# Linear attention's key-value product in 32-column blocks of the array, on one Trainium2 core

## The chip, the cores and the metric

The kernel runs on one core of one Trainium2 chip. The metric is the device time of one execution in microseconds. Times of several executions are given as their median; the profile is of one further execution, with a time of its own.

## What is computed

The program is one perceiver block on a sequence of 512 tokens of width 512: cross attention over 8192 context rows, then a linear attention over the 512 tokens, then a gated mixture of experts with a short convolution. The change lies in the linear attention, whose core is, with 16 heads of 32 columns each:

```python
q = relu(rmsnorm(q, qn_w)); k = relu(rmsnorm(k, kn_w))      # split into 16 heads of 32
kv = jnp.einsum('bhnd,bhne->bhde', k, v)                     # one 32 x 32 matrix per head
out = jnp.einsum('bhnd,bhde->bhne', q, kv)
k_sum = k.sum(axis=2)
normalizer = jnp.einsum('bhnd,bhd->bhn', q, k_sum) + EPS_DEN
out = out / normalizer[..., None]
```

## The kernel before

The kernel is written engine by engine: each engine has one function whose statements run in the order in which they stand, and engines wait for each other with semaphores. No scheduler reorders anything. The main part, 64 key tiles of cross attention, runs to about 388 us. What follows is a chain of stages with far less work each: the output projection of cross attention with a layer norm, the projections to keys, values and queries, the linear attention, its output projection with the next layer norm, and the experts.

**Tiles.** The 512 tokens are four tiles of 128 (index `t`, `TT` = 4). The 512 columns are four chunks of 128 (index `c`, `C` = 4); a chunk holds `HG` = 4 heads of `DH` = 32 columns. `ks` holds the keys after norm and relu, `[128 tokens, t, 512]`. `vs` holds the values, `[128 tokens, t, chunk, VW]` with `VW` = 132: 128 value columns and, behind them, four columns of ones (written once by GpSimd, L574), which make the sum over the keys come out of the same product. All are plain fp32, not the split pairs of fp32r that the rest of the kernel works with.

**The key-value product** (TensorE, L1655). For each token tile `t` and chunk `c` one matmul takes 128 key columns as the stationary operand and the 132 columns of `vs` as the moving one, and sums over `t` into PSUM bank `KV_BANKS[c]`. The result is 128 x 132: all key columns of the chunk against all value columns of the chunk, so also the products of one head's keys with another's values, which aren't wanted. There are 16 such instructions; the profile shows each as two passes, with a weight load ahead of each, since the operands are fp32.

**The mask** (VectorE, L1240). When chunk `c` is complete (`kv_psum`), VectorE multiplies its 128 x 132 result by `kvmask`, which has ones on the four 32 x 32 diagonal blocks and at the one ones-column of each head, and zeros elsewhere, and writes `kv[:, c, :]` to SBUF (`kv_ready`). GpSimd makes the mask early in the program, with nine memsets (L523, L529, L532).

**The query product** (TensorE, L1665, function `linear`). For each token tile one matmul per chunk takes the queries `qrT` against `kv[:, c, :]`, 132 moving columns: 128 output columns and four normalizers. VectorE adds the epsilon to the normalizers (L1245), inverts them (L1248) and scales the outputs (L1251) into `heads`, which TensorE transposes (L1395) for the output projection.

**Order around it.** On TensorE the values of tile 2 and 3 are projected last, the key-value product follows at once, and then `linear(0)` to `linear(2)`. Ahead of tile `t` of the product TensorE waits for `k_ready` (VectorE's relu, L1200) and `v_ready` (ScalarE's copy of the value projection from PSUM into `vs`, L807). `linear(0)` waits for `kv_ready` chunk by chunk. GpSimd meanwhile splits expert weights (L579, L581), and waits for the query product only at L598.

Of the kernel before, what the change touches and what calls it, by code (L numbers as in the profile page):

```python
# [11 lines left out]
P = 128  # L12
# [24 lines left out]
VW = P + HG  # L37
# [8 lines left out]
E = 8  # L46
# [25 lines left out]
def perceiver_block(nc, x, ctx_t, ctx_n, wq_t, wk_in, wv_in, wo_t, wqkv_in, wout_in, pieces, cols_in, rows_in, out):  # L72
    with ExitStack() as stack:
# [94 lines left out]
        kvmask = at(172.5, "kvmask", [P, VW])  # L168
# [14 lines left out]
        vs = at(80, "vs", [P, TT, C, VW])  # L183
# [281 lines left out]
        def _(pool):  # L465
# [62 lines left out]
            for h in range(HG):  # L528
                pool.memset(kvmask[h * DH:(h + 1) * DH, h * DH:(h + 1) * DH], 1.0).then_inc(masks_ready, 1)  # L529
                made += 1  # L530
                pool.wait_ge(masks_ready, made)
                pool.memset(kvmask[h * DH:(h + 1) * DH, P + h:P + h + 1], 1.0).then_inc(masks_ready, 1)  # L532
                made += 1
                pool.wait_ge(masks_ready, made)
# [39 lines left out]
            pool.memset(vs[:, :, :, P:VW], 1.0).then_inc(pads_ready, 1)  # L574
# [52 lines left out]
        MASKS = 2 + 2 * HG + E - 1  # L627
# [7 lines left out]
        def _(act):  # L635
# [169 lines left out]
            def keep_v(t):  # L805
                act.wait_ge(v2_psum, t + 1)
                act.copy(vs[:, t, :, 0:P], bank[:, V_BANKS[t], :].rearrange("p (c k) -> p c k", c=C)).then_inc(v_ready, 1)  # L807
# [77 lines left out]
        def _(dve):  # L885
# [351 lines left out]
            for c in range(C):  # L1237

                dve.wait_ge(kv_psum, c + 1)
                dve.tensor_tensor(kv[:, c, :], bank[:, KV_BANKS[c], 0:VW], kvmask[:], ALU.mult).then_inc(kv_ready, 1)  # L1240

            for t in range(TT):
                dve.wait_ge(la_psum, t + 1)
                la = bank[:, LA_BANKS[t]:LA_BANKS[t] + 2, 0:2 * VW].rearrange("p b (g w) -> p b g w", g=2)
                dve.tensor_scalar(norm[:, t].rearrange("p (b g) h -> p b g h", b=2), la[:, :, :, P:VW], den_eps[:, t:t + 1], None,  # L1245
# [4 lines left out]
                for b in range(2):  # L1250
                    ins = dve.tensor_tensor(  # L1251
                        heads[:, t, b * 2 * P:(b + 1) * 2 * P].rearrange("p (g h e) -> p g h e", g=2, h=HG),
                        la[:, b, :, 0:P].rearrange("p g (h e) -> p g h e", h=HG),
                        rnorm[:, t, 2 * b:2 * b + 2, :].unsqueeze(3).to_broadcast([P, 2, HG, DH]), ALU.mult)
# [136 lines left out]
        def _(pe):  # L1391
# [259 lines left out]
            for t in range(TT):  # L1651
                pe.wait_ge(k_ready, t + 1)
                pe.wait_ge(v_ready, t + 1)
                for c in range(C):
                    ins = pe.matmul(bank[:, KV_BANKS[c], 0:VW], ks[:, t, c * P:(c + 1) * P], vs[:, t, c, :],  # L1655
                                    start=(t == 0), stop=(t == TT - 1))
# [180 lines left out]
```

## Time and profile before

| | |
|---|---|
| median of 3 runs | 533.45 us (532.47 to 534.0) |
| the profiled execution | 532.71 us, span 530.6 us |
| TensorE busy (matmuls) | 526.2 us, 99% of the span |
| VectorE, ScalarE, GpSimd busy | 68%, 46%, 37% |
| the key-value product on TensorE | 434.29 to 438.05 us |

The span runs from the first to the last instruction; 2.1 us of the execution's time lie outside it. The profile gives a matmul and its weight load as separate entries, PE and PEld. A matmul's entry begins when it is taken up and includes the way through the array, so entries of successive matmuls overlap, and what one costs in a row of equals is the distance between their starts, not the length of an entry. The chain of waits follows the work back from the last instruction to whatever released each step.

### The profile page before, as it was taken

How to read it: one execution, taken by the hardware profiler on the slowest of the kernel's cores; microseconds unless marked ns; L12 is line 12 of the kernel's file. 1: busy time of each engine (PE TensorE's matmuls, PEld its weight loads, DVE VectorE, ACT ScalarE, POOL GpSimd, SP SyncE). 2: the span in 40 equal slices, each digit the busy share in tenths (PEclk: the TensorE clock that was granted, in tenths of full speed). 3: DMA queues.
4: the chain of work that ended last, by engine and by line, in shares of the span. 5: the costliest groups of instructions: out<-in, count | busy, mean ns of one | idle time of the engine just before them, and what ended most of it. 6: DMA issues, size and time to landing. Idle time of an engine off the chain costs nothing.

```text
span 530.6 us, 6778 instructions
## 1 busy us (share of the span) xinstructions
PE 526.2 (99%) x2446; PEld 438.7 (83%) x2446; DVE 362.4 (68%) x624; ACT 243.7 (46%) x392; POOL 198.9 (37%) x134
## 2 busy tenths in 40 slices
PE   9999999999999999999999999999999999999997
PEld 8888888888888888888888888888888888888886
DVE  5573757867668685557878464999966358548747
ACT  5743434746444453545445444567365322552210
POOL 3727050331112212243145432547349939800000
PEclk9999999999999999999999999999999999999999
DMA  8821232332422242422322221243420404200002
GB/s 293 324 76 44 80 111 88 126 113 80 159 80 79 81 141 98 158 80 97 141 79 80 81 80 41 79 164 115 160 79 20 140 2 156 82 1 0 2 0 79
DMA packets 15152, 51.58 MB, mean 97 GB/s; under 512 B 1808, under 2 KB 2320, under 8 KB 14480
## 3 DMA queue, kind: packets, MB, share of 16 engines
q1 hardware_dynamic: 14976, 51.03, 27.0%
q8 instruction: 19, 0.31, 0.2%
q10 hardware_dynamic: 144, 0.13, 0.1%
q14 instruction: 13, 0.11, 0.1%
HBM read 50.11 MB, written 1.05 MB: 96 GB/s over the span
## 4 chain that ended last, share of the span: by engine, by line
PE 95%; DVE 2%; ACT 1%; DMA 1%; SPq 0%; issue 0%
PE bank L1405 26%; PE bank L1520 11%; PE bank L1531 11%; PE bank L1533 11%; PE bank L1521 11%; PE bank L1522 11%; PE bank L1532 11%; PE bank L1395 1%; DMA wo_raw<-wo_t 1%; PE bank L1655 1%; PE bank L1665 1%; DVE stats L897 0%; ACT xn L653 0%; DVE xT_l L913 0%; PE bank L1784 0%; DVE wv_l L923 0%
## 5 line engine op out<-in xcount | busy, mean ns | idle before, releaser
L558 POOL TENSOR_TENSOR cn_l<-raw_n,cn_h 128x1024 fp32r<-128x1024 f32 x32 | 77.7, 2428 | 197.3 <-ACT cn_h L719 197.3
L737 ACT COPY ring<-bank 128x512 f32<-128x512 f32 x64 | 37.7, 589 | 148.3 <-PE bank L1522 148.0
L1032 DVE TENSOR_TENSOR top<-top,bank 128x512 f32<-128x512 f32 x60 | 41.2, 686 | 88.6 <-ACT ring L737 88.5
L1520 PE MATMUL bank<-qk_h,ct_h 128*128 128x512 f32 x256 | 99.6, 389 | 0.0
L1522 PE MATMUL bank<-qk_h,ct_l 128*128 128x512 f32 x256 | 99.6, 389 | 0.0
L1521 PE MATMUL bank<-qk_l,ct_h 128*128 128x512 f32 x256 | 99.6, 389 | 0.0
L1531 PE MATMUL bank<-ph,cn_h 128*128 128x512 f32 x256 | 99.6, 389 | 0.0
L1532 PE MATMUL bank<-pl,cn_h 128*128 128x512 f32 x256 | 99.6, 389 | 0.0
L1533 PE MATMUL bank<-ph,cn_l 128*128 128x512 f32 x256 | 99.6, 389 | 0.0
L1533 PEld LDWEIGHTS bank<-ph,cn_l 128*128 128x128 f32 x256 | 48.1, 188 | 10.1
L1522 PEld LDWEIGHTS bank<-qk_h,ct_l 128*128 128x128 f32 x256 | 48.0, 188 | 10.1
L1520 PEld LDWEIGHTS bank<-qk_h,ct_h 128*128 128x128 f32 x256 | 48.1, 188 | 10.0
L1532 PEld LDWEIGHTS bank<-pl,cn_h 128*128 128x128 f32 x256 | 48.0, 188 | 10.0
L1521 PEld LDWEIGHTS bank<-qk_l,ct_h 128*128 128x128 f32 x256 | 48.1, 188 | 9.9
L1531 PEld LDWEIGHTS bank<-ph,cn_h 128*128 128x128 f32 x256 | 48.0, 188 | 9.8
L1078 DVE TENSOR_TENSOR ring<-ring,shift_b 128x512 f32<-128x512 f32 x64 | 56.0, 882 | 0.0
L744 ACT ACTIVATE ph<-ring 128x512 fp32r<-128x512 f32 x64 | 40.5, 634 | 17.7 <-PE bank L1533 9.2
L1087 DVE TENSOR_TENSOR pl<-bank,ph 128x512 fp32r<-128x512 f32 x64 | 43.7, 683 | 1.4 <-ACT bank L749 1.3
L1101 DVE TENSOR_TENSOR psum_keys<-psum_keys,bank 128x512 f32<-128x512 f32 x63 | 42.6, 676 | 0.1
L962 DVE TENSOR_TENSOR ct_l<-raw_t,ct_h 128x1024 fp32r<-128x1024 f32 x32 | 40.1, 1255 | 1.3 <-ACT ct_h L710 1.3
L749 ACT ACTIVATE bank<-ring 128x512 f32<-128x512 f32 x64 | 37.8, 591 | 1.3 <-DVE psum_keys L1101 1.3
L710 ACT CAST ct_h<-raw_t 128x1024 fp32r<-128x1024 f32 x32 | 33.4, 1044 | 0.0
(249 smaller groups left out, 860.6 us busy)
## 6 DMA issues: line engine op xcount, KB each, us to landing
raw_t<-ctx_t SPq DMA_DIRECT2D x32, 512.0 KB, 4.2
raw_n<-ctx_n SPq DMA_DIRECT2D x32, 512.0 KB, 3.3
piece_raw<-pieces SPq DMA_DIRECT2D x12, 512.0 KB, 3.3
xs<-x SPq DMA_DIRECT2D x4, 256.0 KB, 5.4
wq_raw<-wq_t SPq DMA_DIRECT2D x4, 256.0 KB, 6.2
wk_raw<-wk_in SPq DMA_DIRECT2D x1, 1024.0 KB, 8.0
w_k_raw<-wqkv_in SPq DMA_DIRECT2D x1, 1024.0 KB, 7.6
w_out_raw<-wout_in SPq DMA_DIRECT2D x1, 1024.0 KB, 5.4
```

The costliest lines, as they stand in the source:

```text
L558: pool.tensor_tensor(cn[p % CNB][1][:], raw_n[p % 2][:], cn[p % CNB][0][:].bitcast(F32), ALU.subtract).then_inc(cnl_ready, 1)
L1032: dve.tensor_tensor(top[:], top[:], bank[:, S_BANKS[i % 2], :], ALU.max).then_inc(max_done, 1)
L1078: dve.tensor_tensor(ring[:, q % RING, :], ring[:, q % RING, :], shift_b[q // SB % 2][:], ALU.subtract).then_inc(sub_done, 1)
L1087: dve.tensor_tensor(pl[q % PB][:], bank[:, p_bank(q), :], ph[q % PB][:].bitcast(F32), ALU.subtract).then_inc(pl_ready, 1)
L1101: dve.tensor_tensor(psum_keys[:], psum_keys[:], bank[:, p_bank(q), :], ALU.add).then_inc(den_done, 1)
L1405: ins = pe.matmul(bank[rows, dst, cols], a, b, start=(starts and c == 0 and k == 0), stop=(stops and c == n - 1 and k == 2))
L1520: pe.matmul(bank[:, dst, :], ct[i // 2 % 2][0][:, c, keys], qk[0][:, c, :], start=(c == 0), stop=False)
L1521: pe.matmul(bank[:, dst, :], ct[i // 2 % 2][0][:, c, keys], qk[1][:, c, :], start=False, stop=False)
L1522: ins = pe.matmul(bank[:, dst, :], ct[i // 2 % 2][1][:, c, keys], qk[0][:, c, :], start=False, stop=(c == C - 1))
L1531: pe.matmul(bank[:, c, :], keys[0][:, q % 2, d], ph[q % PB][:], start=first, stop=False)
L1532: pe.matmul(bank[:, c, :], keys[0][:, q % 2, d], pl[q % PB][:], start=False, stop=False)
L1533: return pe.matmul(bank[:, c, :], keys[1][:, q % 2, d], ph[q % PB][:], start=False, stop=final)
```

## The change

The product is now done head by head. For each token tile and each of the 16 heads one matmul takes the 32 key columns of that head as the stationary operand and 33 moving columns, that head's 32 values and one column of ones. It is placed on the 32 columns of the array, and so writes the 32 PSUM partitions, that belong to the head's place in its chunk (`tile_position=(0, h * DH)`). Four heads fill the 128 partitions of the same bank, 33 columns wide. The count of matmul instructions goes from 16 to 64. `kv_psum` is still raised once a chunk, by its fourth head.

VectorE's mask step now reads the 128 x 33 result four times over (a broadcast with stride zero) and multiplies by a mask of four groups of 33 columns, so that `kv[:, c, :]` again has 132 columns, now ordered as four heads of 32 and 1. The values `vs` are laid out as 16 groups of 33 columns, and the readers of the query product follow that layout. The mask needs four memsets for its ones in place of eight.

On TensorE, at the end of the value projection, the rows before and now (`vs,ks` is the key-value product, `kv,qrT` the query product, `w_v` the value projection, `ident,heads` a transpose):

```order
 L1405 MATMUL bank<-w_v_l,xT_h 128x512
 L1405 MATMUL bank<-w_v_h,xT_l 128x512
-L1655 MATMUL bank<-vs,ks 128x132 x16
-L1665 MATMUL bank<-kv,qrT 128x132 x12
+L1657 MATMUL bank<-vs,ks 32x33 x64
+L1668 MATMUL bank<-kv,qrT 128x132 x12
 L1395 MATMUL bank<-ident,heads 128x128 x4
-L1665 MATMUL bank<-kv,qrT 128x132 x4
+L1668 MATMUL bank<-kv,qrT 128x132 x4
 L1395 MATMUL bank<-ident,heads 128x128 x4
 L1405 MATMUL bank<-w_out_h,xT_h 128x512
```

Nothing else moved on TensorE: 16 matmuls of 128 x 132 became 64 of 32 x 33 in the same place. With the semaphores that each row waits for, the same place now is:

```order
L1657 MATMUL bank<-vs,ks 32x33 [waits k_ready,v_ready,squares_ready,pads_ready]
L1657 MATMUL bank<-vs,ks 32x33 x15
L1657 MATMUL bank<-vs,ks 32x33 [waits v_ready,k_ready]
L1657 MATMUL bank<-vs,ks 32x33 x15
L1657 MATMUL bank<-vs,ks 32x33 [waits v_ready,k_ready]
L1657 MATMUL bank<-vs,ks 32x33 x15
L1657 MATMUL bank<-vs,ks 32x33 [waits v_ready,k_ready]
L1657 MATMUL bank<-vs,ks 32x33 x15
L1668 MATMUL bank<-kv,qrT 128x132 [waits kv_ready,qrT_ready]
L1668 MATMUL bank<-kv,qrT 128x132 [waits kv_ready] x3
```

The waits are those of before: one pair ahead of each token tile, then one per chunk ahead of the query product; only the 3 instructions behind each tile's first have become 15.

The diff, with the layout lines that only follow from it left in:

```diff
-VW = P + HG
+HW = DH + 1
+VW = HG * HW
...
-        kvmask = at(172.5, "kvmask", [P, VW])
+        kvmask = at(172.5, "kvmask", [P, HG, HW])
...
-        vs = at(80, "vs", [P, TT, C, VW])
+        vs = at(80, "vs", [P, TT, C * HG, HW])
...
             for h in range(HG):
-                pool.memset(kvmask[h * DH:(h + 1) * DH, h * DH:(h + 1) * DH], 1.0).then_inc(masks_ready, 1)
-                made += 1
-                pool.wait_ge(masks_ready, made)
-                pool.memset(kvmask[h * DH:(h + 1) * DH, P + h:P + h + 1], 1.0).then_inc(masks_ready, 1)
+                pool.memset(kvmask[h * DH:(h + 1) * DH, h, :], 1.0).then_inc(masks_ready, 1)
...
-            pool.memset(vs[:, :, :, P:VW], 1.0).then_inc(pads_ready, 1)
+            pool.memset(vs[:, :, :, DH:HW], 1.0).then_inc(pads_ready, 1)
...
-                act.copy(vs[:, t, :, 0:P], bank[:, V_BANKS[t], :].rearrange("p (c k) -> p c k", c=C)).then_inc(v_ready, 1)
+                act.copy(vs[:, t, :, 0:DH], bank[:, V_BANKS[t], :].rearrange("p (n k) -> p n k", k=DH)).then_inc(v_ready, 1)
...
-                dve.tensor_tensor(kv[:, c, :], bank[:, KV_BANKS[c], 0:VW], kvmask[:], ALU.mult).then_inc(kv_ready, 1)
+                dve.tensor_tensor(kv[:, c, :].rearrange("p (h w) -> p h w", h=HG),
+                                  bank[:, KV_BANKS[c], 0:HW].unsqueeze(1).to_broadcast([P, HG, HW]), kvmask[:],
+                                  ALU.mult).then_inc(kv_ready, 1)
...
-                la = bank[:, LA_BANKS[t]:LA_BANKS[t] + 2, 0:2 * VW].rearrange("p b (g w) -> p b g w", g=2)
-                dve.tensor_scalar(norm[:, t].rearrange("p (b g) h -> p b g h", b=2), la[:, :, :, P:VW], den_eps[:, t:t + 1], None,
+                la = bank[:, LA_BANKS[t]:LA_BANKS[t] + 2, 0:2 * VW].rearrange("p b (g h w) -> p b g h w", g=2, h=HG)
+                dve.tensor_scalar(norm[:, t].rearrange("p (b g) h -> p b g h", b=2), la[:, :, :, :, DH], den_eps[:, t:t + 1], None,
...
-                        la[:, b, :, 0:P].rearrange("p g (h e) -> p g h e", h=HG),
+                        la[:, b, :, :, 0:DH],
...
-                    ins = pe.matmul(bank[:, KV_BANKS[c], 0:VW], ks[:, t, c * P:(c + 1) * P], vs[:, t, c, :],
-                                    start=(t == 0), stop=(t == TT - 1))
+                    for h in range(HG):
+                        n = c * HG + h
+                        ins = pe.matmul(bank[h * DH:(h + 1) * DH, KV_BANKS[c], 0:HW], ks[:, t, n * DH:(n + 1) * DH],
+                                        vs[:, t, n, :], start=(t == 0), stop=(t == TT - 1),
+                                        tile_position=(0, h * DH))
                     if t == TT - 1:
                         ins.then_inc(kv_psum, 1)
```

## Rows read from the trace of the kernel before

**Rows 1.** The page: busy time, granted clock by slices, chain by engine.

```profile
PE 526.2 (99%) x2446; PEld 438.7 (83%) x2446; DVE 362.4 (68%) x624; ACT 243.7 (46%) x392; POOL 198.9 (37%) x134
...
PEclk9999999999999999999999999999999999999999
...
PE 95%; DVE 2%; ACT 1%; DMA 1%; SPq 0%; issue 0%
```

**Rows 2.** The chain from 400 to 450 us: start, length, what.

```profile
407.23 27.22 PE bank L1405 x120
434.45 3.60 PE bank L1655 x32
438.05 2.84 PE bank L1665 x24
440.89 0.45 PE bank L1395 x4
441.34 0.02 issue
441.36 0.59 ACT xT_h L646
441.96 0.02 issue
441.98 0.70 DVE xT_l L913
```

**Rows 3.** Line L1655, loads and matmuls: ns min/median/max, first and last start, forms.

```profile
L1655 PEld LDWEIGHTS bank<-vs,ks x32: 187/190/190, 434.1 to 437.7; 128*128 128x128 f32 x32
L1655 PE MATMUL bank<-vs,ks x32: 273/276/276, 434.3 to 437.8; 128*128 128x132 f32 x32
```

**Rows 4.** The timeline from 433 to 444 us: start, length, engine, what.

```profile
434.29 3.76 PE L1655 MATMUL bank<-vs,ks 128*128 128x132 f32 x32
434.49 0.59 ACT L807 COPY vs<-bank 128x512 f32<-128x512 f32 x1 [2.13 <-PE bank L1405]
...
437.51 0.90 DVE L1240 TENSOR_TENSOR kv<-bank,kvmask 128x132 f32<-128x132 f32 x4 [4.19 <-PE bank L1655]
...
437.95 2.94 PE L1665 MATMUL bank<-kv,qrT 128*128 128x132 f32 x24
```

**Rows 5.** Weight loads of line L1705 by shape: count, busy, mean ns, idle before.

```profile
L1705 PEld LDWEIGHTS bank<-xT_h,wr 128*16 128x16 f32 x4 | 0.4, 96 | 0.4
```

**Rows 6.** The timeline at 473 us: the smallest matmuls and their loads.

```profile
473.24 0.32 PEld L1773 LDWEIGHTS bank<-ident,score_rows 16*128 16x128 f32 x4 [0.35 <-issue]
```

**Rows 7.** Line L1773: its loads and matmuls.

```profile
L1773 PEld LDWEIGHTS bank<-ident,score_rows x4: 133/136/138, 473.2 to 473.4; 16*128 16x128 f32 x4
L1773 PE MATMUL bank<-ident,score_rows x4: 207/208/230, 473.2 to 473.5; 16*128 16x16 f32 x4
```

**Rows 8.** Line L1484, 17.2 to 17.7 us: TensorE's queue at two successive waits.

```profile
L1484 PEldq EVENT_SEMAPHORE  x2: 51/51/51, 17.4 to 17.5; - x2
```

**Rows 9.** Line L1240, the mask step, in its tile's instructions.

```profile
L1240 DVE TENSOR_TENSOR kv<-bank,kvmask x4: 284/286/295, 437.5 to 438.1; 128x132 f32<-128x132 f32 x4
```

**Rows 10.** Stretches: length, busy time of the engines, granted clock, DMA.

```profile
434.29:438.05 3.76, 3.76 (x34) 3.69 (x33) 0.54 (x3) 0.59 (x1) 3.45 (x3) 1.00 0.02 4
438.05:442.82 4.77, 4.62 (x41) 4.41 (x41) 3.59 (x12) 0.70 (x2) 4.58 (x4) 1.00 0.42 128
```

**Rows 11.** GpSimd's timeline from 76 us and from 448 us.

```profile
77.57 0.09 POOL L532 MEMSET kvmask<- 32x1 f32 x1
77.72 1.07 POOL L536 MEMSET lower<- 128x1 f32 x7
94.32 2.40 POOL L558 TENSOR_TENSOR cn_l<-raw_n,cn_h 128x1024 fp32r<-128x1024 f32 x1 [15.53 <-ACT cn_h L719]
...
448.35 0.12 POOL L598 MEMSET xf<- 128x12 f32 x1
```

More of the change, by code:

```diff
@@ L626, in perceiver_block @@
         X2_BANKS = (4, 5, 6, 7)
-        MASKS = 2 + 2 * HG + E - 1
+        MASKS = 2 + HG + E - 1
         def p_bank(q):
```

## The prediction

> **What bounds the kernel now.** I read the page first, then the chain of waits in the stretch of the change, then the instructions of the changed line. On the page TensorE is busy for 99% of the span and makes 95% of the chain, at the full granted clock in every slice [rows 1]. So time on TensorE counts one for one unless something else is late. The chain from 400 to 450 us shows this for the place: 27.22 us of projections run straight into the key-value product, 3.60 us in 32 passes, and that into the query product, 2.84 us in 24 passes; then come a transpose, a step of ScalarE and one of VectorE, each released by the one before [rows 2]. All of it hangs on the product, and nothing there waits for an engine that the product doesn't feed. Whatever the 3.60 us become is therefore passed on in full to the end, with one exception: how soon the mask step lets the query product begin.
>
> A pass is a weight load of 128 columns (190 ns as an entry) and a matmul of 132 (276 ns) [rows 3]. 32 matmul entries fill 3.76 us [rows 4], so one pass follows the other after (3.76 - 0.276) / 31 = 0.112 us.
>
> **The change part by part.** *The product itself.* 16 instructions of two passes become 64 of two passes, if fp32 keeps its two passes at this shape: 128 passes, each with a load of 32 columns and a matmul of 33. The columns that stream through the array are the same in sum (128 x 33 = 32 x 132), and so are the loaded ones (128 x 32 = 32 x 128). If a quarter of the columns cost a quarter of the time, nothing would change. What decides is what a pass costs besides its columns, and whether passes on different columns of the array run beside each other.
>
> Matmul side: 0.112 us for 132 columns is 0.85 ns a column, so 33 columns take 28 ns. Load side: a load of 16 columns takes 96 ns [rows 5], one of 128 takes 190 [rows 3], so a column costs 94 / 112 = 0.84 ns and the fixed part of an entry is 82 ns, which overlaps the work ahead of it. 32 columns then take 27 ns. What comes on top is seen only at the smallest matmuls of the trace, four transposes with 16 moving columns and loads of 128: four loads in 0.32 us [rows 6], an entry being 136 ns [rows 7], so one pair follows the other after (0.32 - 0.136) / 3 = 61 ns. Of its load 136 - 82 = 54 ns are columns, which leaves 7 to 8 ns of hand-over between a load and the next. I take for the new pass the load's 27 ns plus 8 = 35 ns, over the matmul's 28. 128 x 35 ns = 4.48 us against 3.60: **+0.9 us**.
>
> The bounds of this term: from above the 61 ns of the small pair as it stands, if it is a cost per pair and not one of its 128 loaded columns: 128 x 61 = 7.8 us, +4.2. From below, passes that run beside each other on different columns of the array, which the trace never shows since every matmul there uses all columns. The two passes of one head use the same columns and stand next to each other, so side by side each pair of passes costs at least about one pass: 64 x 35 = 2.24 us, -1.4. If even that overlapped, the instruction stream would limit: TensorE's queue went past two successive waits with twelve matmuls between them in under 0.2 us [rows 8], some 14 ns a pair or less.
>
> *A page against the change.* The Trainium skill, "TensorEngine Tiling (Array Packing)", Instruction Overhead, warns not to take the tiling factor from a dimension that is already small, since a matmul of one column takes as long as one of 60. By the estimate from that page's 60 cycles at the full clock, 25 ns a matmul, the sum stays near zero (128 x 25 = 3.2 us); no run here shows that figure yet. The same page, Key Properties, says that a change of tiling mode drains TensorE; by the estimate of a drain as an entry less its streaming (276 - 112 = 164 ns) twice, the sum would be 0.3 us more.
>
> *The mask step.* The mask step reads 33 columns four times where it read 132; it has the same 132 elements a partition, and I leave it at 286 ns [rows 9]. Four steps take 0.90 us [rows 4], 0.2 us a chunk. At 35 ns a pass a chunk of the last tile takes 8 x 35 = 0.28 us, more than VectorE needs. The first mask step begins when the first chunk is complete; it starts now at 437.51 and the query product at 437.95 [rows 4], while TensorE still streams its last passes. Afterwards the three last chunks take 0.84 us, and the way from a chunk's last pass to the query product, now 437.95 less the start of the 26th pass (434.29 + 25 x 0.112 = 437.09), is 0.86 us, 0.78 with the shorter stream. It is covered as before. For the last chunk the cover is the first three chunks of the query product, 6 x 0.112 = 0.67 us; the mask step and its way are the same 0.78 less one slot. So I cost it at nothing; if the cover fails, it costs about 0.1 us.
>
> *The values' copy.* ScalarE ends the last copy into `vs` at 434.49 + 0.59 = 435.08 [rows 4]. Its output now has 16 groups of 33 columns; the count is the same. The fourth tile is reached at 434.29 + 96 x 0.035 = 437.7, so it hides. *GpSimd.* Four memsets fewer save about 0.4 us at 77 us, where GpSimd then stands idle for 15.53 us [rows 11]: nothing. Its wait for the query product (L598) is passed at 448.35, long after that product [rows 11]; 4 us of delay would just reach it, and the expert pieces behind it aren't late on the chain. *VectorE's later readers* take the same counts with another stride: nothing.
>
> *Sum.* +0.9 us on the profiled execution's own 532.71 (span 530.6, and 2.1 around it) gives 533.6. That execution lies 0.74 under the median of the three runs; I add half of that, since neither is the better centre: **534.0 us**.
>
> **The rivals.** *A pair has a price of its own (slower).* If load and matmul of a small pass follow each other without overlap, as the 61 ns of the small pairs can also be read, the product takes 7.8 us and ends 4.2 us later: 537.3. From 41 ns a pass (1.6 us more in 128) this is slower beyond the noise. For it: the only small pairs that the trace has cost just that [rows 6]. Against it: their loads have 128 columns, and 54 ns of them are accounted for by columns; and the queue was passed at 14 ns a pair elsewhere [rows 8]. The Trainium skill, "TensorE: Matmul & The Clock Gate", section "Wait — 56ns, not 53.3ns?", gives about 25 ns as the least distance of two matmuls, and about 62 ns for each where firmware decodes them. By the second the rival would hold (128 x 62 = 7.9 us by estimate); rows 8 speak against that.
>
> *Heads side by side (faster).* If passes of different heads run beside each other, TensorE needs 2.24 us or less. The first three tiles are done at 434.29 + 96 x 0.0175 = 435.97, the first chunk's last pass starts at 436.09, and the query product 0.78 us later at 436.87 in place of 437.95: -1.1 us, or 532.0. The mask step has become the bound, so the gain stops short of TensorE's 1.4. With passes that cost almost nothing the fourth tile waits for the values at 435.08, and the query product begins at about 435.98: -2.0, or 531.1. The Trainium skill, "TensorEngine Tiling (Array Packing)", Theoretical Speedup, allows up to 4x for 32 columns; by it the product alone would take 0.9 us by estimate. Against the full gain: the two passes of one head share their columns, and a queue that starts matmuls in order lets the next head begin only after the second pass has begun.
>
> *The placement does nothing.* If the 32 columns are used one head after another, that is my forecast.
>
> **How the numbers follow.** Chances: about 35 ns a pass, 0.38, 534.0; side by side with two passes in series, 0.22, 532.0; nearly free passes, 0.10, 531.1; a price per pair near 61 ns, 0.27, 537.3; worse, 0.03. A measurement of this kernel can tell some 0.3% (1.6 us) from no change. The first case lies within that, and most of the second (0.17 of 0.22, the rest faster): faster 0.15, same 0.55, slower 0.30. The range reaches from just under the second case, 531.8, to just over the fourth, 537.7; outside are the nearly free passes and the worst.
>
> **What would show it.** In the profile of the changed kernel, 128 entries of the product, with starts 30 to 37 ns apart, and a query product that begins right behind them at about 438.8. The slower rival shows as starts 55 to 65 ns apart; the faster one as starts under 20 ns apart on average, with TensorE idle ahead of the query product, released by the mask step. The forecast would be wrong too if the count of passes isn't 128, or if the granted clock, 1.00 in this stretch and the next [rows 10], fell to the lower of its two levels, 1.2 GHz, while only a quarter of the array is at work: the query product's passes would then double as well, 24 x 0.112 = 2.7 us more.

## The result and the profile after

The changed kernel takes 530.88 us (median of 5 runs, 530.65 to 531.3) against 533.45 for the kernel before (5 runs, 532.47 to 534.0): a ratio of 0.9957, interval 0.9946 to 0.9968, so 2.6 us faster by the medians. (Ratio and interval are worked out from all runs, so here and in the table below the ratio need not equal the quotient of the two medians.) The forecast was 534.0, with a range from 531.8 to 537.7: the time lies below it, on the side of the rival *Heads side by side*. The profiled execution took 530.95 us with a span of 529.1.

The page of the changed kernel, as in [rows 1]: busy time and the chain by engine.

```profile
PE 524.3 (99%) x2542; PEld 436.5 (82%) x2542; DVE 362.2 (68%) x624; ACT 243.7 (46%) x392; POOL 198.4 (38%) x130
...
PE 97%; DVE 1%; ACT 1%; issue 0%; POOL 0%; POOLq 0%
```

TensorE has 96 matmul entries more (2542 against 2446): 128 passes in place of 32, as counted. Its busy time fell by 1.9 us. The chain from 400 to 450 us, as in [rows 2], shows where:

```profile
407.51 27.21 PE bank L1405 x120
434.72 1.21 PE bank L1657 x106
435.93 0.03 issue
435.96 0.31 DVE kv L1238
436.26 0.14 issue
436.40 2.94 PE bank L1668 x24
439.34 0.45 PE bank L1395 x4
```

The projections are the same 27.2 us. The key-value product, 3.60 us of chain before, is 1.21 now, and a piece that wasn't there before stands behind it: 0.31 us of VectorE's mask step with some issue, which TensorE waits for. The timeline of the same place, as in [rows 4] (start, length, engine, what, and the idle time before it):

```profile
434.33 0.39 PE L1405 MATMUL bank<-w_v_h,xT_l 128*128 128x512 f32 x1
434.65 1.25 PEld L1657 LDWEIGHTS bank<-vs,ks 128*32 128x32 f32 x128 [0.35 <-issue]
434.65 1.37 PE L1657 MATMUL bank<-vs,ks 128*32 128x33 f32 x128
434.76 0.60 ACT L805 COPY vs<-bank 128x512 f32<-128x512 f32 x1 [2.12 <-PE bank L1405]
435.96 0.90 DVE L1238 TENSOR_TENSOR kv<-bank,kvmask 128x132 f32<-128x132 f32 x4 [2.35 <-PE bank L1657]
436.37 2.77 PEld L1668 LDWEIGHTS bank<-kv,qrT 128*128 128x128 f32 x24 [0.46 <-issue]
436.40 2.94 PE L1668 MATMUL bank<-kv,qrT 128*128 128x132 f32 x24 [0.38 <-DVE kv L1238]
```

128 entries fill 1.37 us. One of them takes about 197 ns, which the line's own entries show beside those of [rows 3] (ns min/median/max, first and last start):

```profile
L1657 PEld LDWEIGHTS bank<-vs,ks x128: 106/109/114, 434.7 to 435.8; 128*32 128x32 f32 x128
L1657 PE MATMUL bank<-vs,ks x128: 190/197/218, 434.7 to 435.8; 128*32 128x33 f32 x128
```

So one pass follows the other after (1.37 - 0.197) / 127 = 9.2 ns, where 35 was forecast. The start of the row shows how. TensorE's timeline from 434.64 to 434.70 us:

```profile
434.65 0.24 PE L1657 MATMUL bank<-vs,ks 128*32 128x33 f32 x4
```

Four entries of 217 to 218 ns lie within 0.24 us, so they start about (0.24 - 0.218) / 3 = 7 ns apart. The mask step itself costs what it did in [rows 9], and TensorE waits for it 0.38 us, at the full clock, with the engines in the columns length, PE, PEld, DVE, ACT, POOL, granted clock and DMA:

```profile
434.65:436.02 1.37, 1.37 (x129) 1.25 (x128) 0.06 (x1) 0.60 (x1) 1.15 (x2) 1.00 0.00 0
436.02:436.40 0.38, 0.00 (x1) 0.03 (x1) 0.38 (x3) 0.00 (x0) 0.38 (x1) 1.00 0.00 0
```

**The account.** I measure from the start of the last matmul of the value projection (434.06 before, 434.33 after) to the start of the query product (437.95, 436.40): 3.89 us before, 2.07 after, 1.8 less. The passes, from the first start to the last, shrank from 3.485 to 1.17 us (-2.3). The way from that last values matmul to the first pass grew from 0.23 to 0.32 (+0.09), and the way from the last pass's start to the query product from 0.18 to 0.58 (+0.4). Behind it nothing changed: from the query product to the end are 92.7 us in both. The spans confirm the size over all runs: the median span is 530.9 before (66 runs, on the three chips of the experiments) and 529.1 after (11 runs), -1.8. The rest of the 2.6 lies outside the span. There the kernel before has 1.8 to 3.8 us (median 2.0 to 2.1 on each of the three chips) and the changed kernel 1.8 to 1.9. Of the experiments below, layout_only, with the matmuls of before, has 1.8 to 3.5, and every kernel with more matmuls has 1.7 to 1.9, narrow_full among them, which uses the whole array. So this part goes neither with the layout nor with the place on the array; why it differs no run shows. In this one profile the block also begins 0.27 us later than before, with the start of the program.

### The profile page after: what moved, and what is told of

Its sections match the earlier page's. It is cut to its first block, busy times and chain, and to the rows that moved or that the text cites. A ratio compares the mean times of both kernels' runs of the same rounds, so it can differ in the third digit from the quotient of the medians.

```text
span 529.1 us, 6966 instructions
## 1 busy us (share of the span) xinstructions
PE 524.3 (99%) x2542; PEld 436.5 (82%) x2542; DVE 362.2 (68%) x624; ACT 243.7 (46%) x392; POOL 198.4 (38%) x130
## 4 chain that ended last, share of the span: by engine, by line
PE 97%; DVE 1%; ACT 1%; issue 0%; POOL 0%; POOLq 0%
PE bank L1405 27%; PE bank L1520 11%; PE bank L1531 11%; PE bank L1533 11%; PE bank L1521 11%; PE bank L1522 11%; PE bank L1532 11%; PE bank L1395 1%; PE bank L1452 1%; PE bank L1416 1%; PE bank L1668 1%; PE bank L1430 1%; DVE xT_l L911 0%; PE bank L1787 0%; ACT xn L651 0%; DVE stats L895 0%
```

## The experiments

The theory after the result: passes on different columns of the array run beside each other, and also the second pass of a head doesn't hold the next head back; the gain ends at the mask step. The rivals: a narrow pass is cheap wherever it lies, or the new layout of values and mask does it. The table has each kernel's time, the ratio to the runs of the kernel before on the same chip (medians from 533.03 to 533.45) with its interval, the mean distance of pass starts, and the stretch of the account above, from the last values matmul to the query product. In chunk_major, chunk_major_waits and chunk_pairs the mean distance includes a wait for the values in the midst of the passes, of 0.33, 0.42 and 0.18 us. In waits_first and chunk_major TensorE also stops behind the first pass of the query product, which the stretch doesn't include.

| kernel | us (runs) | ratio | passes, ns apart | stretch, us |
|---|---|---|---|---|
| before | 533.45 (5) | 1 | 32, 112 | 3.89 |
| changed | 530.88 (5) | 0.9957 (0.9946 to 0.9968) | 128, 9.2 | 2.07 |
| changed, again | 531.01 (6) | 0.9951 (0.9935 to 0.9966) | 128, 9.2 | 2.07 |
| layout_only | 533.38 (12) | 1.0006 (0.9993 to 1.002) | 32, 112 | 3.89 |
| one_group | 533.19 (10) | 0.9998 (0.9989 to 1.0007) | 128, 32.0 | 4.50 |
| heads_outer | 532.43 (10) | 0.9976 (0.9965 to 0.9987) | 128, 20.2 | 3.52 |
| sixteen_in_a_row | 532.98 (8) | 0.999 (0.9979 to 1.0) | 128, 26.5 | 4.08 |
| two_heads | 531.28 (4) | 0.996 (0.9945 to 0.9976) | 64, 29.6 | 2.64 |
| narrow_full | 553.02 (2) | 1.0365 (1.034 to 1.039) | 128, 171 | 22.13 |
| chunk_major | 531.99 (11) | 0.997 (0.9959 to 0.998) | 128, 11.7 | 1.93 |
| waits_first | 531.65 (8) | 0.9974 (0.9964 to 0.9983) | 128, 8.7 | 1.99 |
| chunk_major_waits | 534.78 (5) | 1.0025 (1.0009 to 1.004) | 128, 12.4 | 4.86 |
| chunk_pairs | 530.57 (5) | 0.9954 (0.9941 to 0.9966) | 128, 10.8 | 1.81 |

All diffs are against the changed kernel, which ran once more as after_again:

> The changed kernel once more, as the companion of the next kernel and to see whether its gain over the kernel before is the 1.8 us that the trace accounts for (531.2 beside 533.0) or the 2.6 us between the first medians (530.5). Four column groups side by side explain 1.8 us; anything beyond would need a second cause.

The same kernel unaltered repeats its time within 0.13 us, and its passes are again 9.2 ns apart. Beside the kernel before on the same chip it is 2.3 us faster by the medians (531.01 and 533.27) and 1.8 by the median spans (529.2 and 531.0): the column groups explain the 1.8, and the part outside the span is again the rest.

**layout_only: everything but the placement.** The 16 wide matmuls of before, on the new layout; the mask step (not shown) reads 132 columns once, as before, and not 33 four times.

```diff
...
-                    for h in range(HG):
-                        n = c * HG + h
-                        ins = pe.matmul(bank[h * DH:(h + 1) * DH, KV_BANKS[c], 0:HW], ks[:, t, n * DH:(n + 1) * DH],
-                                        vs[:, t, n, :], start=(t == 0), stop=(t == TT - 1),
-                                        tile_position=(0, h * DH))
+                    ins = pe.matmul(bank[:, KV_BANKS[c], 0:VW], ks[:, t, c * P:(c + 1) * P],
+                                    vs[:, t, c * HG:(c + 1) * HG, :], start=(t == 0), stop=(t == TT - 1))
```

> All of the change but the placement: values in 16 groups of 33, the mask in four groups with four memsets fewer, and the product again as 16 matmuls of the full array with 132 columns. Theory A (four column groups of the array run side by side, and that is the gain) and theory B (a pass of 33 columns is cheap wherever it stands): the product takes 32 passes, 112 ns apart, 3.6 us, and the time is that of the kernel before, 533.4 us within 0.8. Theory C (the gain comes from layout, mask or GpSimd): about 531.

Its timeline has the product of before:

```profile
434.56 3.76 PE L1655 MATMUL bank<-vs,ks 128*128 128x132 f32 x32
```

3.76 us for 32 entries, as in [rows 4], a stretch of 3.89 us and a ratio of 1.0006. The layout of values and mask and the fewer memsets are worth nothing. The broadcast read of the mask step isn't in this kernel; it is in the next one, which gains nothing either, and its step takes 286 ns in the changed kernel as before. So the gain comes from the placed passes alone.

**one_group: the same 64 narrow matmuls, all on columns 0 to 31.** The results of a chunk's four heads stand side by side in the first 32 partitions, so the mask step, which still reads all 128, doesn't multiply the reference's product; sizes and counts are unchanged.

```diff
-                        ins = pe.matmul(bank[h * DH:(h + 1) * DH, KV_BANKS[c], 0:HW], ks[:, t, n * DH:(n + 1) * DH],
-                                        vs[:, t, n, :], start=(t == 0), stop=(t == TT - 1),
-                                        tile_position=(0, h * DH))
+                        ins = pe.matmul(bank[0:DH, KV_BANKS[c], h * HW:(h + 1) * HW], ks[:, t, n * DH:(n + 1) * DH],
+                                        vs[:, t, n, :], start=(t == 0 and h == 0), stop=(t == TT - 1 and h == HG - 1),
+                                        tile_position=(0, 0))
```

> All 64 matmuls on the same 32 columns of the array (the results of the four heads stand side by side in the first 32 partitions, so the mask step reads a product that isn't the reference's on the other 96). Theory A: passes follow each other by a load of 27 ns and 8 of hand-over, 35 ns, 128 of them 4.5 us; against the changed kernel 3.3 us more of product and 0.4 less of idle time behind it, about 533.8 us. Theory B: 128 passes 9 ns apart, 1.2 us, about 530.9.

Its timeline, and the query product right behind the last pass without a wait:

```profile
434.35 4.25 PE L1657 MATMUL bank<-vs,ks 128*32 128x33 f32 x128
438.53 0.72 PE L1668 MATMUL bank<-kv,qrT 128*128 128x132 f32 x4
```

With its median entry of 194 ns a pass follows the other after (4.25 - 0.194) / 127 = 32 ns. This is the forecast's case, run: 35 ns forecast, 32 measured, a stretch 0.6 us longer than before, a median span 0.5 us longer (531.4 against 530.9) and a time that can't be told from before, as the part outside the span is shorter. A narrow pass is not cheap by itself; four column groups make 32.0 / 9.2 = 3.5 times as many of them in the same time. (A group of columns writes 32 partitions of PSUM of its own; the runs don't tell the one from the other. Nor do they show what keeps four groups from 32.0 / 4 = 8.0 ns.) It also explains the four entries 7 ns apart in the changed kernel: one group takes a pass only every 32 ns, so four starts within about 20 ns must lie on four groups, and TensorE can't have waited there for the second pass of the first head, though that head's instruction stands ahead of the others.

**heads_outer and sixteen_in_a_row: longer rows on one column group.** The first exchanges the loops, so that 8 passes of one group (four chunks of two) stand in a row; the second takes two token tiles together, 16 in a row.

```diff
-                for c in range(C):
-                    for h in range(HG):
+                for h in range(HG):
+                    for c in range(C):
```

```diff
-            for t in range(TT):
-                pe.wait_ge(k_ready, t + 1)
-                pe.wait_ge(v_ready, t + 1)
-                for c in range(C):
-                    for h in range(HG):
+            for u in range(0, TT, 2):
+                pe.wait_ge(k_ready, u + 2)
+                pe.wait_ge(v_ready, u + 2)
+                for h in range(HG):
+                    for c in range(C):
+                        for t in (u, u + 1):
```

> The changed kernel with the two inner loops exchanged: the four chunks of head 0 first, then of head 1, and so on; eight passes in a row now stand on the same 32 columns. Theory A with matmuls taken up strictly in order: eight passes at 35 ns before the next column group can begin, 4.5 us for the product, and the chunks complete only at the end, about 534. Theory A with a queue that looks past a waiting instruction: between 9 and 35 ns a pass, 531 to 534. Theory B: 9 ns a pass, 1.2 us, 531.2 (the first chunk completes 0.2 us later).

> Heads outermost over two token tiles at a time: 16 passes in a row on the same 32 columns, where exchanging the loops gave eight. If TensorE finds work for other column groups only among the next instructions of its queue, and eight passes are near the edge of that, passes start 26 to 32 ns apart, the product takes 3.3 to 4.1 us and the time is 532.8 to 533.6. If the reach isn't limited, it stays at about 20 ns and 532.4.

The timelines of the two, heads_outer first:

```profile
434.47 2.76 PE L1657 MATMUL bank<-vs,ks 128*32 128x33 f32 x128
```

```profile
434.52 3.56 PE L1658 MATMUL bank<-vs,ks 128*32 128x33 f32 x128
```

With entries of about 0.2 us that is 20.2 and 26.5 ns a pass. Had TensorE to start matmuls in the order of the queue, each change of group would save no more than 32 - 7 = 25 ns, since only the next group's first pass could join the last of the row. There are 15 changes of group in the first kernel and 7 in the second. From the first start to the last, one_group takes 4.06 us and these two 2.56 and 3.36, so a change saves (4.06 - 2.56) / 15 = 0.10 us and (4.06 - 3.36) / 7 = 0.10 us, three passes of 32 ns in both. The single starts in the two traces show the same: 45 passes of heads_outer and 21 of sixteen_in_a_row, three at each change, begin within 8 ns of the pass before them, where in one_group no pass begins sooner than 29 ns after the last. A trace doesn't name the group of a pass, but an order kept strictly could give only one such start at each change. So TensorE starts some three passes of the next group while passes of this one still wait, and no more: of the gain over one group, rows of 8 keep (32.0 - 20.2) / (32.0 - 9.2) = 0.52 and rows of 16 only 0.24.

**two_heads: 64 columns, 66 moving.** Half as many matmuls, two column groups; the mask step (not shown) reads 66 columns twice.

```diff
...
-                    for h in range(HG):
-                        n = c * HG + h
-                        ins = pe.matmul(bank[h * DH:(h + 1) * DH, KV_BANKS[c], 0:HW], ks[:, t, n * DH:(n + 1) * DH],
-                                        vs[:, t, n, :], start=(t == 0), stop=(t == TT - 1),
-                                        tile_position=(0, h * DH))
+                    for j in range(2):
+                        n = c * HG + 2 * j
+                        ins = pe.matmul(bank[2 * j * DH:2 * (j + 1) * DH, KV_BANKS[c], 0:2 * HW],
+                                        ks[:, t, n * DH:(n + 2) * DH], vs[:, t, n:n + 2, :],
+                                        start=(t == 0), stop=(t == TT - 1), tile_position=(0, 2 * j * DH))
```

> Two heads at a time on 64 columns of the array, 66 moving columns: 32 matmuls, 64 passes. Theory A: a load of 64 columns takes 54 ns and 8 of hand-over, two groups side by side, so passes start 31 ns apart, 2.0 us for the product, 0.8 more than in the changed kernel, of which the idle time behind it takes up nothing: about 531.6 us. Theory B: 64 passes at 9 to 18 ns, 0.6 to 1.2 us, 530.4 to 530.9.

```profile
434.60 2.09 PE L1658 MATMUL bank<-vs,ks 128*64 128x66 f32 x64
436.93 0.46 PE L1669 MATMUL bank<-kv,qrT 128*128 128x132 f32 x2 [0.24 <-DVE kv L1238]
```

That is TensorE's timeline: (2.09 - 0.222) / 63 = 29.6 ns a pass, or 59 on each of the two groups, close to 66 x 0.85 = 56 by columns. The stretch is 2.64 us, between before and the changed kernel. So the gain grows with the number of groups, and a small matmul has no large price of its own.

**narrow_full: the 33 moving columns without the narrow load.** Every pass loads all 128 columns again; the mask step (not shown) reads 132 columns once, as before.

```diff
...
-                        ins = pe.matmul(bank[h * DH:(h + 1) * DH, KV_BANKS[c], 0:HW], ks[:, t, n * DH:(n + 1) * DH],
-                                        vs[:, t, n, :], start=(t == 0), stop=(t == TT - 1),
-                                        tile_position=(0, h * DH))
+                        ins = pe.matmul(bank[:, KV_BANKS[c], h * HW:(h + 1) * HW], ks[:, t, c * P:(c + 1) * P],
+                                        vs[:, t, c * HG + h, :], start=(t == 0 and h == 0), stop=(t == TT - 1 and h == HG - 1))
```

> The product on the full array with 33 moving columns: each of the 64 matmuls loads all 128 key columns of the chunk and moves one head's 33 (the mask then works on 132 columns, as before). It measures what a load of 128 costs when only 33 columns move behind it. If the load is the limit: 107 ns and 8 of hand-over, 115 ns a pass, 128 passes 14.7 us, 544.5 us. If loads are hidden and the moved columns count: 30 ns a pass, 3.9 us, 533.5.

The price was right and the time was not. Stretches of this kernel, with the granted clock as the third number from the end:

```profile
434.00:440.00 6.00, 6.00 (x54) 5.89 (x52) 0.00 (x0) 0.59 (x1) 5.13 (x4) 1.00 0.14 36
440.00:446.00 6.00, 6.00 (x32) 6.00 (x31) 0.00 (x0) 0.00 (x0) 5.85 (x4) 0.52 0.42 139
446.00:450.00 4.00, 4.00 (x21) 4.00 (x20) 0.00 (x0) 0.00 (x0) 2.46 (x2) 0.50 0.46 152
...
462.00:470.00 8.00, 7.85 (x44) 6.51 (x44) 6.55 (x18) 2.68 (x5) 6.88 (x5) 1.00 0.18 66
```

At the full clock a pass follows the other after 111 to 112 ns (by the starts of its entries): the load of 128 columns sets the distance, though only 33 columns move. Then the granted clock fell from 1.00 to 0.5, the 1.2 GHz level, and each pass took about twice as long. TensorE hadn't been idle for a moment; it had done nothing but full loads with few moving columns. So a pass is bound by its load where the load is wider than the stream, as the forecast had worked it out. At 111 ns throughout, 128 passes would have taken 14.2 us; they took 21.7, and these 7.5 us are the clock (the table's 171 ns is a mean over both levels). Behind the product the clock was still low: from the query product to the end are 94.9 us, 2.2 more than in the changed kernel.

**chunk_major: chunk by chunk, so that the mask step starts early.** All four tiles of one chunk, then the next; ScalarE's last copy is split into halves so that the first chunks needn't wait for all of it.

```diff
...
-            for t in range(TT):
-                pe.wait_ge(k_ready, t + 1)
-                pe.wait_ge(v_ready, t + 1)
-                for c in range(C):
+            pe.wait_ge(k_ready, TT)
+            pe.wait_ge(v_ready, TT - 1)
+            for c in range(C):
+                for t in range(TT):
+                    if t == TT - 1 and c % 2 == 0:
+                        pe.wait_ge(v_ready, TT + c // 2)
...
```

> The changed kernel with the product ordered chunk by chunk (all four token tiles of chunk 0, then of chunk 1, ...) and ScalarE's last copy of values in two halves, so that chunk 0 is complete as soon as the first half is there. If the mask step is what the query product now waits for, chunk 0 is complete 0.4 to 0.5 us earlier and the query product begins that much earlier: 0.4 us less than the changed kernel, 530.5 us. If TensorE waits for something else there (its queue, the change of placement), the query product begins as before and the time is the same, 530.9.

The chain of chunk_major:

```profile
435.28 1.15 PE bank L1659 x93
436.43 0.31 PE bank L1677
436.74 0.95 issue
437.69 2.75 PE bank L1677 x23
```

The query product does begin without waiting for VectorE, but after its first pass TensorE stands still for 0.95 us, and nothing that the profile shows releases it ("issue"). The kernel takes 1.0 us more than the changed one on the same chip (531.99 against 531.01). A new cost, then, and not in the mask step.

**waits_first: only the waits moved.** The passes stand as in the changed kernel.

```diff
+            pe.wait_ge(k_ready, TT)
+            pe.wait_ge(v_ready, TT - 1)
             for t in range(TT):
-                pe.wait_ge(k_ready, t + 1)
-                pe.wait_ge(v_ready, t + 1)
+                if t == TT - 1:
+                    pe.wait_ge(v_ready, TT)
```

> The changed kernel with nothing moved but waits: TensorE's queue waits for all four tiles of keys and three of values ahead of the product's first pass, where it waited tile by tile. They are all met 0.9 us before that pass begins, so the engine itself loses nothing. In the chunk-by-chunk kernel, which had these waits, TensorE stood for 1 us behind the first pass of the query product, and the fetch of 16 KB of its instructions that came 4.6 us ahead of the query product in the changed kernel came only 1.0 us ahead. Theory F (the queue, held at the early waits, fetches its next instructions too late for 256 instructions that are used up in 1.2 us): the fetch comes late here too and the same stop of about 1 us appears, 532 us. Rival O (that stop comes from the order of the passes or the halved copy): 530.9, no stop.

Its chain has such a stop too, again behind the first pass of the query product:

```profile
434.56 1.14 PE bank L1659 x109
435.70 0.03 issue
435.73 0.30 DVE kv L1238
436.03 0.14 issue
436.17 0.35 PE bank L1670
436.52 0.43 issue
436.95 2.75 PE bank L1670 x23
```

What the stopped kernels share shows in the DMA activity: a single packet on q8, a queue that the profile marks "instruction". I take it to fetch TensorE's instructions a block at a time. In the kernel before it moves 19 packets of 16 KB, and between the last nine of them TensorE takes 255 entries (loads, matmuls, waits) on average; in the changed kernel, whose TensorE has 192 entries more, it moves 20. In waits_first, from 434 to 437 us (40 slices of 75 ns, a digit for the busy share of each):

```profile
DMA  0000000000800000000000000000000000000000
...
q8 instruction: 1, 0.02, 2.1%
```

In chunk_major, from 435 to 437 us (slices of 50 ns):

```profile
DMA  0000000900000000000000000000000000000000
...
q8 instruction: 1, 0.02, 3.0%
```

And in the changed kernel, from 431 to 434 us:

```profile
DMA  0000000000700000000000000000000000000000
...
q8 instruction: 1, 0.02, 2.0%
```

One block of 16 KB (0.02 MB) is fetched there, at about 434.77, 435.36 and 431.76. The queue stops and resumes at 436.95 and 437.69 in the first two, 2.2 and 2.3 us after the fetch. In the changed kernel the fetch begins 4.6 us ahead of the query product, and there is no stop.

The place of the stop fits too. Ahead of it the trace of waits_first and that of chunk_major each have 2067 matmuls, 2068 weight loads and 154 other entries of TensorE, waits above all: 4289 in sum. The third kernel that stopped, which comes next, has 2066, 2066 and 157 ahead of its stop, again 4289, though another instruction stands there. The stop goes with a place in the stream of instructions, as the end of a block would.

**chunk_major_waits: chunk_major with its waits put back one by one**, the copy in halves included. I took the early waits for what delays the fetch.

```diff
...
-            for t in range(TT):
-                pe.wait_ge(k_ready, t + 1)
-                pe.wait_ge(v_ready, t + 1)
-                for c in range(C):
+            for c in range(C):
+                for t in range(TT):
+                    if c == 0:
+                        pe.wait_ge(k_ready, t + 1)
+                        pe.wait_ge(v_ready, t + 1)
+                    elif t == TT - 1 and c == 2:
+                        pe.wait_ge(v_ready, TT + c // 2)
...
```

> The chunk-by-chunk kernel with the waits tile by tile again, as in the changed kernel. Theory F (late fetch): the stop of 1 us behind the first pass of the query product is gone, the fetch lies 4 to 5 us ahead of the query product, and the time is 530.8, about that of the changed kernel since TensorE waits 0.3 us for the values in the middle. Rival O (order of the passes): the stop stays, 532.

Missed: the stop grew, to 2.78 us ahead of the query product. The chain, then the DMA from 436.5 to 438 us (slices of 37.5 ns):

```profile
435.32 1.14 PE bank L1659 x86
436.46 2.78 issue
439.24 2.86 PE bank L1678 x23
```

```profile
DMA  0000000090000000000000000000000000000000
...
q8 instruction: 1, 0.02, 3.9%
```

The fetch begins at 436.81, 0.55 us after the last pass has begun, and TensorE resumes at 439.24, 2.4 us behind it. As in chunk_major, the queue waits for the fourth tile's values with only 24 passes ahead of that wait, so this doesn't explain the later fetch; what sets off the fetch, I can't say. The profiled run took 533.74 us. Three of the five runs, 534.8 to 535.1 us, show a mean granted clock of 0.997 and spans 1.0 to 1.3 us longer than the 532.0 of the profiled one; none of the three was profiled, so this part of the median is unexplained. Three stops of 0.43, 0.95 and 2.78 us all end 2.2 to 2.4 us after the fetch has begun, and the kernel with the largest, more than the whole gain of the change, differs from chunk_major only in its waits.

**chunk_pairs: two chunks at a time, waits tile by tile.** The mask step is fed early, ScalarE's last copy is in halves, and the waits come tile by tile as in the changed kernel.

```diff
...
-            for t in range(TT):
-                pe.wait_ge(k_ready, t + 1)
-                pe.wait_ge(v_ready, t + 1)
-                for c in range(C):
+            for b in range(2):
+                for t in range(TT):
+                    if b == 0:
+                        pe.wait_ge(k_ready, t + 1)
+                        pe.wait_ge(v_ready, t + 1)
+                    elif t == TT - 1:
+                        pe.wait_ge(v_ready, TT + 1)
+                    for c in (2 * b, 2 * b + 1):
...
```

> Waits tile by tile, the product ordered by pairs of chunks (four token tiles of chunks 0 and 1, then of 2 and 3), and ScalarE's last copy of values in two halves. The passes of three tiles for two chunks (0.44 us) fill most of the wait for the first half of the values. If the mask step is what the query product waits for in the changed kernel, it begins 0.3 us earlier: 530.6 us, the best of all, though near what a measurement can tell. If not, 530.9; with a late fetch of instructions 531.9.

Its timeline:

```profile
434.56 1.57 PE L1660 MATMUL bank<-vs,ks 128*32 128x33 f32 x128
434.66 0.65 ACT L809 COPY vs<-bank 128x256 f32<-128x256 f32 x2 [2.13 <-PE bank L1410]
...
435.61 0.98 DVE L1243 TENSOR_TENSOR kv<-bank,kvmask 128x132 f32<-128x132 f32 x4 [2.11 <-PE bank L1660]
```

The mask step starts 0.35 us earlier, while passes still run, and the query product follows the passes without a wait for VectorE: a stretch of 1.81 us against 2.07. The block of instructions is fetched at 431.54, 4.5 us ahead of the query product, and there is no stop, with the copy in halves and the early feed of the mask step as in the kernels that stopped. The time, 530.57 us, is 0.3 below the changed kernel's and the intervals of the two ratios overlap, so the profile shows this gain and the times alone don't. It is the lowest of all kernels that ran.

## Why the prediction was wrong

**Right: what bounds the stretch.** It said that whatever the 3.60 us become is passed on in full, except for the mask step's hand-over. The stretch became 1.8 us shorter, and so did the span.

**Right: the price of a pass that runs alone.** 35 ns forecast, 32 ns in one_group. Of the 35, the load's 27 ns fit. The 8 ns of hand-over were too much, and their working doesn't stand: it gave the small pairs' 128 loaded columns 54 ns, where the forecast's own 0.84 ns a column makes 107.5. The runs leave some 4 to 5 ns by estimate (32 - 27 in one_group, 59 - 54 on a group of two_heads, 111.5 - 107.5 in narrow_full). That 35 came out so near was in part luck. The doubt whether a small pair costs 61 ns (*A pair has a price of its own*) is settled: none of the narrow passes cost that. Why the small pairs cost 61 ns is still open: their loads had 128 columns on 16 rows, and in narrow_full loads of 128 columns on 128 rows came 111 ns apart.

**Wrong: that passes come one after another.** The forecast took the serial 35 ns as the likeliest, though no row of the kernel before could show two passes on different columns. ("Every matmul there uses all columns" isn't so, as the loads of 16 columns in [rows 5] show, but those four all begin at the same column.) A quantity that the trace can't show was given the value of the one case that it does show. On four column groups the passes came 9.2 ns apart, about 37 ns on each group.

**Wrong: the step that held the side-by-side rival down.** It said "The two passes of one head use the same columns and stand next to each other, so side by side each pair of passes costs at least about one pass", 17.5 ns a pass at best, and called less than that "nearly free passes" with a chance of 0.10. TensorE isn't bound to the queue's order there: the first four starts are 7 ns apart on four groups, and rows of 8 and 16 save three passes (0.10 us) at each change of group, where strict order would save less than one. A pair of passes came every 18.4 ns, not every 35. By the Trainium skill, "TensorEngine Tiling (Array Packing)", Theoretical Speedup, 32 columns give up to 4x; the trace comes to 3.5x. The rule that the forecast set against the change, from the Trainium skill, "TensorEngine Tiling (Array Packing)", Instruction Overhead, about 25 ns a matmul by the estimate, doesn't hold between column groups: 9.2 ns were measured. Within one group, at 32 ns, it didn't bind.

**Right: where the gain ends.** The rival said that the query product then follows the first chunk's last pass by 0.78 us, with TensorE idle and released by the mask step. That pass is the 104th; by the mean distance it starts at 434.65 + 103 x 0.0092 = 435.60, and the query product at 436.40: 0.80. chunk_pairs shows that it is this wait, since feeding the mask step earlier removes it. The two rivals' -1.1 and -2.0 us enclose the measured -1.8.

**The mask step's hand-over.** The forecast costed it at nothing, or 0.1 us if its cover failed. That held only for passes 35 ns apart: at 9.2 ns the cover is gone, and TensorE waits 0.38 us, as the rival had it.

**Right: what else was costed at nothing.** The mask step itself keeps its 286 ns, the values' copy its 0.60 us, and layout_only, with all of the edit but the placement and the broadcast read, runs in the time of before. The fourth tile is reached at 434.65 + 96 x 0.0092 = 435.53, the copy ends at 435.36: it still hides, by 0.2 us. The granted clock stayed at 1.00.

**The size outside the sum.** The forecast's own sum for nearly free passes gave 531.1; the kernel ran 0.2 below it with passes that weren't quite so cheap. The sum speaks of the span, and there it fits; 0.5 to 0.8 us of the medians' difference (2.3 and 2.6) lie outside the span, as told above.

## What to carry to other kernels

Many small matmuls on their own column groups of the array do run beside each other, and their price must be worked out per group: here 32 ns a pass on one group, 9.2 on four, as long as neighbours in the queue lie on different groups within a few passes (20.2 ns with 8 of a group in a row, 26.5 with 16). Making matmuls narrow without spreading them gained nothing (one_group), and narrowing the stream alone with full loads lost much (narrow_full). Where a block gets this short, look at once at what reads its result and at how many instructions it sends through the queue: the next bounds were a 0.3 us step of VectorE and, in three variants, a stop that goes with the fetch of instructions.

## What the runs showed of the hardware

**Instruction fetch.** The product's 128 loads and 128 matmuls, 256 entries in 1.2 us, use up instructions far faster than the work around them (32 entries of each kind took 3.5 us before). The Trainium skill, "Runtime: NRT & Kernel Launch", Instruction fetch mechanics, tells of blocks of 16 KiB, 256 instructions, whose crossing is mostly hidden; the packets' 0.02 MB fit that, and the crossing was hidden in the changed kernel, but stops of 0.43, 0.95 and 2.78 us stand behind it in waits_first, chunk_major and chunk_major_waits. That the fetch causes these stops rests on its timing, the same 2.2 to 2.4 us in three kernels, on their place, behind the same 4289 entries in each, and on waits_first, which moved waits and nothing else. No run set the moment of the fetch by itself, and what starts it stays open.

**The clock.** In narrow_full the granted clock was 1.00 from 434 to 440 us and 0.5, the 1.2 GHz level, from 446 to 450, with TensorE busy throughout with full-width loads and 33 moving columns; it was 1.00 again from 462 us, behind the product. What brought it down no run sets apart. The changed kernel's 128 passes, over in 1.4 us, kept 1.00.

**The change of placement.** The first narrow pass starts 0.32 us after the last values matmul where the wide one started 0.23 after it: 0.09 us. The Trainium skill, "TensorEngine Tiling (Array Packing)", Key Properties, says that a change of tiling mode drains TensorE; the trace shows at most these 0.09 us at the entry, less than the 0.164 of the estimate. At the exit the changed kernel waits for VectorE anyway; in one_group, which doesn't, the query product starts 0.12 us after the last narrow pass, where before it started 0.18 us after the last wide one, so no drain shows there.
